# Sandwich layer of attention and a mixture of experts: a reordered head, and centring of the FFN output by an fp32 product

## The edit

The down weights are no longer centred on VectorE. The output of the FFN, which was turned by transposes (a matmul with the identity), is turned by an fp32 product with I - 1/128 instead, which subtracts the mean of the 128 features. The staging area of the down weights moves to chunks 7 and up of the expert weights' buffer, so that the first seven chunks can be loaded before the down weights are split.

The gate weights of a half are turned by one transpose of 32 columns in place of four of 8. In the head, VectorE normalises the second half of batch 0, the copies needed only later are moved behind the upper parts, the value products are moved behind the scores and get their bias by a matmul, statistics of batch 1 are put into waits of the maximum, three FFN steps in place of two stand ahead of the loop, and the gate stands ahead of them. Matmuls whose result is not used (`warm`, `fill`) are added and moved. For batch 1 the key terms come from small matmuls in place of products on GpSimd and a sum on VectorE.

```diff
...
             def spread(f, g):
                 n = NH * f + g
                 sp.wait_ge(wT_ready, n + 1)
-                sp.dma_start(wT_rows[f, g], wT[:, g * HALF:(g + 1) * HALF]).then_inc(wT_stored, 16)
+                sp.dma_start(wT_rows[f, g].rearrange("e (t p) -> (e t) p", p=P), wT[:, g, :]).then_inc(wT_stored, 16)
                 sp.wait_ge(wT_stored, 16 * (n + 1))
                 for c in range(NR):
+                    if n == 0 and c == DOWN_SLOT:
+                        sp.wait_ge(wd_split, 1)
                     if n > 0:
                         sp.wait_ge(u_used, (n - 1) * NR + c + 1)
                     for r0, r1, e in PIECES[c]:
                         sp.dma_start(WS[r0:r1, c, :], wT_rows[f, g, e:e + 1, :].to_broadcast([r1 - r0, HALF])
                                      ).then_inc(ws_loaded[c], 16)
-            sp.wait_ge(wd_split, 1)
             for f in range(NB):
                 spread(f, 0)
                 spread(f, 1)
...
+            pow_attention(0, 0)
             pow_ln1(1, 0)
             pow_ln1(1, 1)
-            pow_attention(0, 0)
-            key_products(1, 0)
-            key_products(1, 1)
+            pow_attention(0, 1)
             pow_ln2(0, 0)
-            pow_attention(0, 1)
-            pool.wait_ge(down_centred, 1)
-            split_down(0, DOWN_CUT)
+            pool.wait_ge(wd_loaded, 48)
+            split_down(0, 2)
             pow_ln2(0, 1)
-            pool.wait_ge(down_centred, 2)
+            split_down(2, DOWN_CUT)
+            pool.wait_ge(wn_ready, 1)
             split_down(DOWN_CUT, NC - 1)
             split_down(NC - 1, NC, LASTC).then_inc(wd_split, 1)
...
+            def warm(n):
+                for _ in range(n):
+                    nc.tensor.matmul(GB[1][:, 0:P], ident[:, :], ident[:, :], start=True, stop=True)
+
+            pe.wait_ge(ident_ready, 1)
+            warm(8)
+            pe.wait_ge(qk_loaded, 16 * 2)
             nc.tensor.transpose(SC[0][:, 0:P], Wqk_s[:, 0, :], ident[:, :])
             nc.tensor.transpose(SC[0][:, P:2 * P], Wqk_s[:, 1, :], ident[:, :]).then_inc(prep_ps, 1)
+            warm(1)
             pe.wait_ge(prep_act, 1)
-            nc.tensor.matmul(GB[0][:, 0:P], WqkT[:, 1, :], WqkT[:, 0, :], start=True, stop=True)
-            nc.tensor.matmul(GB[0][:, P:P + 1], WqkT[:, 0, :], bqk[:, 1:2], start=True, stop=True)
-            nc.tensor.matmul(GB[0][:, P + 1:P + 2], bq_rep[:, :], bqk[:, 1:2], start=True, stop=True)
-            nc.tensor.matmul(GB[0][:, 2 * P:3 * P], bq_rep[:, :], WqkT[:, 1, :], start=True, stop=True
+            nc.tensor.matmul(GB[0][:, 0:P], WqkT[:, 1, :], WqkT[:, 0, :], start=True, stop=True).then_inc(prep_ps, 1)
+            warm(2)
+            pe.wait_ge(small_loaded, 16 * 2)
+            nc.tensor.matmul(GB[2][:, 0:1], WqkT[:, 0, :], bqk[:, 1:2], start=True, stop=True)
+            nc.tensor.matmul(GB[2][:, 2:3], WqkT[:, 1, :], bqk[:, 0:1], start=True, stop=True)
+            pe.wait_ge(prep_act, 2)
+            nc.tensor.matmul(GB[2][:, 1:2], bq_rep[:, :], bqk[:, 1:2], start=True, stop=True)
+            nc.tensor.matmul(GB[2][:, P:2 * P], bq_rep[:, :], WqkT[:, 1, :], start=True, stop=True
                              ).then_inc(prep_ps, 1)
...
-            def values(b, h, alone=False):
-                bank = [GB[2], DB][h] if alone else front_bank(b, h, "values")
-                pe.wait_ge(ylo if b == 1 else klo, NH * b + h + 1)
-                if alone:
+            def bias(h):
+                if h == 0:
+                    pe.wait_ge(key_row, 1)
+                    pe.wait_ge(prep_dve, 1)
+                else:
                     pe.wait_ge(gwT_ready, 1)
-                for t in range(TPH):
+                pe.wait_ge(values_centred, 1)
+                nc.tensor.matmul(value_bank(0, h)[:, :], ones[0:1, :], bv_b[0:1, None, :].to_broadcast([1, TPH, P]),
+                                 start=True, stop=False)
+
+            def values(b, h, tiles=range(TPH)):
+                bank = value_bank(b, h)
+                pe.wait_ge(klo, NH * b + h + 1)
+                if b == 0:
+                    pe.wait_ge(yf_ready, h + 1)
+                for t in tiles:
                     i = h * TPH + t
                     last = nc.tensor.matmul(bank[:, t * P:(t + 1) * P], YF[:, i * P:(i + 1) * P], Wv_s[:, :],
+                                            start=b > 0, stop=b > 0 or t == TPH - 1)
+                if TPH - 1 in tiles:
+                    last.then_inc(v_ps, 1)
+
+            def key_columns(b):
+                pe.wait_ge(v_ev, values_stored(b, 0))
+                pe.wait_ge(yf_ready, NH * (b + 1))
+                for t in range(NT):
+                    last = nc.tensor.matmul(front_bank(b, 0, "columns")[:, t:t + 1], YF[:, t * P:(t + 1) * P], wkbq[:, :],
                                             start=True, stop=True)
-                last.then_inc(v_ps, 1)
+                last.then_inc(column_ps, 1)
...
                 if h == 0 and not alone:
                     pe.wait_ge(out_ready, NH * (b - 1) + 1)
                 if h == 1 and not last and not alone:
-                    pe.wait_ge(v_ev, NH * (b + 1) + 1)
+                    pe.wait_ge(v_ev, values_stored(b + 1, 0))
+                if h == 0 and alone:
+                    pe.wait_ge(lg_ready, 1)
                 if h == 1 and alone:
-                    pe.wait_ge(y2lo, NH * b + 1)
+                    pe.wait_ge(wT_ready, 1)
                 pe.wait_ge(wn_ready, b + 1)
-                for t in range(TPH):
-                    last = nc.tensor.transpose(gate_bank(b, h)[0:NE, t * P:(t + 1) * P], wn[:, h * TPH + t, :], ident[:, :])
-                last.then_inc(wT_ps, 1)
+                nc.tensor.transpose(gate_bank(b, h)[0:NE * TPH, 0:P], wn[:, h, :, :].rearrange("p e t -> p (e t)"), ident[:, :]
+                                    ).then_inc(wT_ps, 1)
...
@@ -711,7 +777,11 @@
                 if b is None and g == 0:
                     pe.wait_ge(wT_ready, NH * f + 1)
                 pe.wait_ge(fo_ev, NH * f + g + 1)
-                transposes(bank, lambda t: OF[:, g, t * P:(t + 1) * P]).then_inc(fT_ps, 1)
+                pe.wait_ge(centring_ready, 1)
+                for t in range(TPH):
+                    last = nc.tensor.matmul(bank[:, t * P:(t + 1) * P], OF[:, g, t * P:(t + 1) * P], centring[:, :],
+                                            start=True, stop=True)
+                last.then_inc(fT_ps, 1)
...
@@ -740,6 +810,9 @@
                         keys(b, 1)
                     if k == 6 and not first:
                         values(b, 1)
+                    if k == HEAD_STEPS and first:
+                        values(b, 1)
+                        key_columns(b)
                     if k == at:
...
@@ -784,45 +857,47 @@
             def fill(n):
                 for _ in range(n):
-                    nc.tensor.matmul(DB[:, :], A_h[:, :], Wg_h[:, 0:HALF], start=True, stop=True)
+                    nc.tensor.matmul(GB[0][:, :], A_h[:, :], Wg_h[:, 0:HALF], start=True, stop=True)
             yT(0, 0)
+            warm(1)
             yT(0, 1)
-            pe.wait_ge(prep_dve, 1)
+            pe.wait_ge(a_lower, 1)
             keys(0, 0)
             keys(0, 1)
+            bias(0)
             pe.wait_ge(identb_ready, 1)
-            pe.wait_ge(values_centred, 1)
-            for u in range(NU):
+            scores(0, 0, alone=True)
+            bias(1)
+            for u in range(1, NU):
                 scores(0, u, alone=True)
-                if u == 5:
-                    values(0, 0, alone=True)
-                if u == 7:
-                    values(0, 1, alone=True)
+            values(0, 0)
             max_row(0)
-            pe.wait_ge(wgu_split, 1)
-            fill(2)
+            values(0, 1, range(2))
             max_all(0)
-            fill(5)
+            values(0, 1, range(2, TPH))
             sum_all(0)
             attend(0, 0)
             attend(0, 1)
+            pe.wait_ge(wgu_split, 1)
+            fill(8)
             yT(1, 0)
-            yT(1, 1)
-            fill(6)
+            fill(8)
             y2T(0, 0)
             keys(1, 0)
-            values(1, 0)
-            keys(1, 1)
-            values(1, 1)
+            fill(2)
+            y2T(0, 1)
+            gate(0, alone=True)
             pe.wait_ge(wgu_split, 2)
             projections(0, 0)
-            y2T(0, 1)
-            fill(4)
-            gate(0, alone=True)
             projections(0, 1)
+            gate_projection(0, 2)
             weightsT(0, 0, alone=True)
+            values(1, 0)
+            yT(1, 1)
+            up_projection(0, 2)
             weightsT(0, 1, alone=True)
+            keys(1, 1)
             body(1, True)
             for b in range(2, NB):
...
+            def yT_upper(b, h):
+                act.wait_ge(yT_ps, NH * b + h + 1)
+                c = slice(h * HALF, (h + 1) * HALF)
```

(219 more changed lines are left out.)

102 lines of the change are left out of this document (65 added, 37 removed).

## The computation

```python
x = x + layernorm(attn(layernorm(x)))
x = x + layernorm(ffn(layernorm(x)))
# attn: causal, one head of 128; the softmax is over the whole score matrix of a batch:
scores = where(causal, q @ k.T / sqrt(128), -1e30)
e = exp(scores - scores.max());  w = e / e.sum();  return w @ v
# ffn: 8 experts of width 176, the best 2 of each token, and a shared expert of width 352:
s = softmax(xf @ gate_w.T);  topw, topi = top_k(s, 2);  topw = topw / (topw.sum() + 1e-20)
y = sum over the chosen e of  w_e * ((silu(xf @ wg[e]) * (xf @ wu[e])) @ wd[e])
return y + (silu(xf @ swg) * (xf @ swu)) @ swd
```

## The kernel as it stood

| | |
|---|---|
| time, median of 3 | 395.92 us (394.83 to 396.49) |
| time of the profiled execution | 393.82 us |
| its span | 392.0 us |
| TensorE (PE) busy | 356.9 us, 91% |
| VectorE (DVE) busy | 259.6 us, 66% |
| ScalarE (ACT) busy | 256.9 us, 66% |
| GpSimd (POOL) busy | 217.9 us, 56% |

### Profiler output for the unedited kernel

How to read it: one execution, slowest core, us unless ns; L and a number is a source line. 1 busy time by engine, 2 the same in 40 slices (tenths; PEclk the granted TensorE clock), 3 DMA queues, 4 the chain that set the end, 5 groups by cost and what they waited for, 6 DMA issues and landing times.

```text
span 392.0 us, 5819 instructions
## 1 busy us (share of the span) xinstructions
PE 356.9 (91%) x1800; PEld 284.9 (73%) x1800; DVE 259.6 (66%) x595; ACT 256.9 (66%) x651; POOL 217.9 (56%) x247
## 2 busy tenths in 40 slices
PE   2887886999999999999999999999999999999992
PEld 2566763768877878768867868767878877887881
DVE  4678566655676794855676894946637884584761
ACT  4764754756698956656699856656697756555651
POOL 4865862512678665312679665411678475666662
PEclk9998998999999999999999999999999999999998
DMA  6910001940210006530220006530220008551000
GB/s 201 263 56 1 1 0 45 254 135 23 69 72 0 2 28 204 131 99 15 78 71 3 27 28 168 154 102 12 80 81 0 28 28 225 177 180 39 28 0 27
DMA packets 27182, 30.74 MB, mean 78 GB/s; under 512 B 3048, under 2 KB 15824, under 8 KB 27152
## 3 DMA queue, kind: packets, MB, share of 16 engines
q1 hardware_dynamic: 26576, 30.24, 26.7%
q10 hardware_dynamic: 576, 0.13, 0.2%
HBM read 28.14 MB, written 2.23 MB: 77 GB/s over the span
## 4 chain that ended last, share of the span: by engine, by line
PE 65%; ACT 13%; DVE 11%; issue 5%; POOL 4%; POOLq 0%; DVEq 0%; ACTq 0%
PE SC L621 8%; PE UB L299 5%; PE GB L299 5%; PE UB L300 5%; PE UB L301 5%; PE GB L301 5%; PE GB L300 5%; PE DB L697 5%; PE DB L700 5%; PE DB L698 4%; ACT OT L851 3%; ACT E L910 3%; PE SC L588 2%; ACT Y L875 2%; PE SC L639 2%
## 5 line engine op out<-in xcount | busy, mean ns | idle before, releaser
L470 POOL TENSOR_TENSOR H_l<-work,H_h 128x512 fp32r<-128x512 f32 (+1 forms) x112 | 144.5, 1292 | 132.2 <-ACT H_h L935 114.3
L935 ACT ACTIVATE H_h<-work 128x512 fp32r<-128x512 f32 (+1 forms) x112 | 70.3, 628 | 19.9 <-DVE work L1282 16.1
L1269 DVE TENSOR_TENSOR work<-UB,WS 128x512 f32<-128x512 f32 x88 | 60.4, 687 | 32.1 <-PE UB L301 30.3
L941 ACT ACTIVATE GB<-GB 128x512 f32<-128x512 f32 x88 | 51.4, 588 | 30.1 <-PE GB L301 29.5
L1282 DVE TENSOR_TENSOR work<-work,GB 128x512 f32<-128x512 f32 x88 | 60.4, 687 | 7.1 <-issue 4.3
L299 PE MATMUL GB<-Y_h,Wg_h 128*128 128x512 f32 (+1 forms) x112 | 47.9, 428 | 0.9 <-DVE wT L1260 0.9
L299 PE MATMUL UB<-Y_h,Wu_h 128*128 128x512 f32 (+1 forms) x112 | 45.1, 403 | 2.5 <-DVE work L1284 1.7
L697 PE MATMUL DB<-H_h,Wd_h 128*128 128x512 f32 (+1 forms) x112 | 45.1, 403 | 0.5 <-ACT OF L949 0.5
L301 PE MATMUL GB<-Y_h,Wg_l 128*128 128x512 f32 (+1 forms) x112 | 44.8, 400 | 0.0
L700 PE MATMUL DB<-H_l,Wd_h 128*128 128x512 f32 (+1 forms) x112 | 44.2, 395 | 0.4 <-POOL H_l L470 0.4
L300 PE MATMUL GB<-Y_l,Wg_h 128*128 128x512 f32 (+1 forms) x112 | 44.5, 397 | 0.0
(11 more groups left out here) (224 smaller groups left out, 666.9 us busy)
## 6 DMA issues: line engine op xcount, KB each, us to landing
WS<-wT_rows SPq DMA_DIRECT2D x32, 256.0 KB, 4.0
WS<-wT_rows SPq DMA_DIRECT2D x16, 224.0 KB, 4.1
WS<-wT_rows SPq DMA_DIRECT2D x16, 192.0 KB, 3.7
WS<-wT_rows SPq DMA_DIRECT2D x16, 160.0 KB, 3.9
WS<-wT_rows SPq DMA_DIRECT2D x16, 128.0 KB, 4.1
out<-X SPq DMA_DIRECT2D x8, 256.0 KB, 2.3
X<-in_L_attn_x SPq DMA_DIRECT2D x3, 512.0 KB, 5.3
WS<-wT_rows SPq DMA_DIRECT2D x16, 96.0 KB, 3.4
```

Of the source, the lines that this page charges most:

```text
L470: nc.gpsimd.tensor_tensor(H_l[0:r, q, :], H[0:r, q, :], H_h[0:r, q, :].bitcast(F32), ALU.subtract).then_inc(lo_ready, 1)
L935: nc.scalar.activation(H_h[0:r, k % RING, :], H[0:r, k % RING, :], ACT.Copy).then_inc(hi_ready, 1)
L941: nc.scalar.activation(GB[s % 3][:, :], GB[s % 3][:, :], ACT.Silu).then_inc(s_ready, 1)
L1269: v.tensor_tensor(TU[:, s % 2, :], UB[s % 2][:, :], WS[:, w, :], ALU.mult).then_inc(u_used, 1)
```

## On the chip

The edit hardly moved the run time (-0.43%).

The changed kernel took 393.94 us (median of 20 executions, 391.69 to 398.79) beside 394.55 us for the kernel before (median of 20, 392.94 to 396.81). The ratio is 0.9957, 95% interval 0.9937 to 0.9976, that is 1.7 us less; ratios and differences between kernels leave out the executions that a lower clock lengthened, so they are not those of the two medians. The forecast was 387 us. The profiled execution took 394.41 us and its span is 392.5 us.

What follows compares the result with a forecast made beforehand. Chains over all engines were taken to bound the head, TensorE's own work the time after about 65 us. About 9.3 us saved in the head and net +1 us in the loop gave -8.3 us: 387 us, range 381 to 393.

Steps and rivals of the forecast that it cites:

- 9.3 us from the head: Ahead of the loop, where chains over all engines set the time: four items, 1.65 + 2.6 + 2.1 + 2.9 us, claimed as saved.
- The chain up to the gate: In the head, before the gate: three savings of 1.65, 2.6 and 2.1 us, together 6.35 us.
- the first norm on VectorE: Head, batch 0: VectorE takes the norm's second half, which took 1.65 us on ScalarE; 1.65 us saved.
- TensorE's wait for epsilon: Head: batch 1's statistics no longer stand ahead of the epsilon TensorE waited for; 2.6 us saved.
- the split of the down weights: Head, second norm: the lower parts, 2.10 us on GpSimd, move largely behind that norm; 2.1 us saved.
- FFN steps in the wait for the gate weights: Head: FFN steps fill TensorE's wait for the gate weights; its 2.9 us counted as saved.
- The 2 or 3 us of values taken out from between the scores: Value work moved from between the scores: 2 or 3 us, taken to return as key columns and fills, so left out.
- The loop: Behind the head: two changes to TensorE's work nearly cancel, +3.7 and -2.7 us, net +1 us.
- the product that centres the FFN output: Loop, TensorE: four fp32 products replace transposes, about 0.47 us more, eight times; +3.7 us.
- turning the gate weights: Loop, TensorE: three of four transposes of 0.15 us dropped, six times; -2.7 us.
- The strongest way to a slower kernel: Loop start: TensorE idles for expert weights and down split while the products' 3.7 us stay; about 398 us, slower chance 0.06.

## Looking back

### Why the prediction was wrong

The forecast was 8.3 us less: 9.3 us from the head (the part ahead of the loop that runs the FFN beside the next batch's attention) and 1 us given back in the loop. Measured were 1.7 us less. The main cause: the head did shorten its chain by 7 us up to the first FFN product (57.30 us for 64.52), but 6.6 us of that were spent before the first down product (69.90 us for 70.51), because TensorE then had to wait for and to do work of batch 1 that the old head had done ahead of its gate, while the chain ran on other engines.

- **The chain up to the gate: right.** Three terms were forecast, 1.65 us from the first norm on VectorE, 2.6 us from TensorE's wait for epsilon and 2.1 us from the split of the down weights, together 6.35 us. The gate ended 7.0 us earlier (its maximum starts at 51.26 us for 58.27). By parts this holds only roughly: the first weighted values start 5.3 us earlier (30.46 us for 35.73), where the first two terms make 4.25 (the wait for epsilon went, and one of 1.2 us for a softmax sum came); from there to the start of the gate another 1.9 us were won, for the split's 2.1.
- **FFN steps in the wait for the gate weights: this step failed.** The 2.9 us that TensorE waited for the gate weights were counted as won in full, as if an earlier first product were an earlier loop. TensorE does the FFN steps in that wait now, but the old head had used its earlier waits for the keys and values of batch 1. In the new order the transposes, keys and values of the second half (3.1 us with the end of the first values) and the key columns (1.7 us) stand behind the gate, and TensorE waits 2.9 us for those keys. The keys wait for two things that come late: VectorE makes the lower part of their input at 60.57 us, behind the gate weights, an FFN product and the values, and ScalarE a full copy at 61.20. With these keys moved behind the products of FFN step 3, the values and key columns a step later and nothing left out, the kernel took 390.3 us, 2.5 us less than the change, a ratio of 0.9893 to the kernel before; part of that can be the clock, as the matmuls behind the shorter wait also came every 0.23 us in place of 0.43.
- **"The 2 or 3 us of values taken out from between the scores come back as key columns and fills, so I leave them out": this term was put at nothing, and failed too.** Set off against each other by guess, they hid 3.1 us of work that had only changed its place and 1.7 us of key columns, which are new on TensorE. Making one key column of eight brought the first down product 1.3 us earlier in the trace, though in the time its effect is near what can be told (0.9934).
- **The loop: right in its sum, by luck in its terms.** +1 us was forecast, as +3.7 for the product that centres the FFN output and -2.7 for turning the gate weights. From the first attention of the loop to the end the kernel before took 298.6 us and the changed one 299.8, so +1.2. With the product alone put into the kernel before it took 301.5, and with transposes put back into the changed kernel (which leaves the centring out) 296.8. So the product cost 2.9 to 3.0 us of time for 8.5 - 4.8 = 3.7 us of busy time, and all else in that stretch gave 1.7 to 1.8. The gate weights were over-sized because the one wide transpose that is left takes 0.27 us, not 0.15: 1.6 - 3.6 = -2.0 us of busy time. The two errors cancelled. Over all executions the kernel before became 3.7 us slower with the product alone (1.0095), and the changed kernel 2.8 us faster with transposes (0.9885); the 3.7 is not the forecast's 3.7, as in the trace part of that run's loss lies ahead of the loop. Each fp32 product appears as two matmul records and takes 8.5/32 = 0.27 us where a transpose took 0.15. The Trainium skill (FP8 and Floating Point Precision, TensorE Precision Notes) says that true fp32 takes four passes through the array; the trace shows two records for each product and does not show passes.
- **Centring on VectorE** was not counted as a gain, and none was seen: with it removed from the kernel before, the product put in and the order of the head left alone, TensorE's waits ahead of the loop stayed the same (2.9 us and 0.9 us for the gate weights).
- **The strongest way to a slower kernel**, a loop whose first steps for the chosen experts wait for the expert weights and the down split, did not come true as put: TensorE had no such wait up to the first attention. But its outline did, a TensorE that stands idle ahead of the loop while the product's price stays. The wait of 2.9 us was for ScalarE's copy behind the first norm of batch 1.

The two parts of the change, taken apart by the runs: all of it but the product (the new head and the fewer transposes of the gate weights) makes the kernel before 4.5 us faster with transposes (0.9885; the centring is left out), and 5.4 us with the product on both sides (0.9957/1.0095 = 0.986); the product takes 2.8 to 3.7 us of that back. With three edits together (those keys later, transposes in place of the product, and one key column of eight) two of six executions took 384.3 and 385.0 us, 8.5 us less than the change, so the places of loss are not one limit.

What stays open is how much the clock takes in the head. Between the first FFN product and the first down product it is little: nine matmuls came there every 0.43 us in place of 0.23, and seven before, so about 2 x 0.2 = 0.4 us of the 6.6 lost. Eleven matmuls without use in the 2.9 us wait kept the matmuls behind it at 0.23 us; in that trace still 5.3 us of the lead at the gate were lost up to the first down product (7.9 us at 50.39, 2.6 at 67.94), and the kernel did not become faster (ratio 0.9969, interval 0.9937 to 1.0002). But the executions of the changed kernel fall into groups: eight spans of 389.9 to 390.3 us at a mean granted clock of 0.979 to 0.985, six of 392.4 to 393.0 at 0.975 to 0.979. The trace read here is one of the latter. With the new head and the product, the stretch from the first attention to the end took 299.8 or 299.9 us in all four traces, the changed kernel's and those with the keys later, with one key column and with the filled wait. So executions differ in the head, and in the quickest of the changed kernel the first attention would start at about 389.9 - 299.8 = 90.1 us (an estimate), 3.3 us earlier than before and not 0.7. Even those keep well under half of the 9.3 us forecast.

### What to carry to other kernels

When a chain ahead of a loop is shortened, follow it to the first instruction of the loop that the bound engine can run only once, and list what that engine must still do until there; waits that vanish may have been the place where other work was done for nothing. A transpose on the bound engine that becomes a product is priced by its busy time, and most of the price came due here (2.9 to 3.0 us of 3.7), while the work taken from an engine that waited anyway gave nothing. A sum that comes out right does not show that its terms are right: here two errors of 0.7 to 1 us cancelled.

### What was not expected of the hardware

TensorE's clock fell while TensorE was busy. In the stretch from 18 to 21 us the granted clock was 0.50 after the change and 1.00 before, although TensorE was busy for 3.00 us of 3.00 in both, and after the change also from 15 to 18 us, where it made, among others, a product of one row that sets the bias (at 16.55 us). Before first, then two rows of after:

```profile
18.00:21.00 3.00, 3.00 (x21) 2.54 (x21) 2.29 (x6) 2.67 (x10) 3.00 (x6) 1.00 0.18 51
```

```profile
15.00:18.00 3.00, 3.00 (x10) 1.27 (x9) 2.17 (x4) 1.01 (x4) 2.92 (x7) 0.97 1.08 273
18.00:21.00 3.00, 3.00 (x14) 2.50 (x13) 1.27 (x3) 1.50 (x7) 2.55 (x4) 0.50 0.18 53
```

(Columns: stretch, us; busy time and count of PE, PEld, DVE, ACT, POOL; granted clock; DMA share; GB/s.) It fell again from 51 to 54 us, with 3.00 us busy of 3.00, right behind the gate's 16 matmul records of 8 columns; ahead of those TensorE had waited for 0.7 us:

```profile
48.00:51.00 3.00, 2.31 (x20) 2.08 (x20) 0.69 (x1) 2.44 (x5) 1.19 (x2) 1.00 0.02 5
51.00:54.00 3.00, 3.00 (x11) 2.37 (x12) 2.32 (x11) 2.20 (x4) 0.00 (x0) 0.66 0.00 0
```

The spacing of the matmuls in the chain agrees: 0.23 us at 51.56 and 51.79 us, 0.43 from 52.38 on. Of the two levels, 1.2 and 2.4 GHz, a matmul of 512 columns every 0.43 us is the lower and every 0.23 us the higher. In the first part of the head the spacing is the surer sign: the first large products ran at 0.43 us in both kernels, in the one before also where the record shows 1.00 (12 to 15 us). The Trainium skill (TensorE: Matmul & The Clock Gate, What's actually happening) says that the slow state is the default and that activity releases it. The keys behind the wait of 2.9 us agree with it: 0.43 us each behind the idle wait, 0.23 us behind the filled one. The lower clock of the busy stretches is not explained by it.

Some small instructions of VectorE took far longer while GpSimd split weights. These two lie within GpSimd's six subtractions of 30.11 to 34.20 us, which took 0.68 us each, and the same two come again for the other half:

```profile
32.22 0.69 DVE L1232 TENSOR_TENSOR vs_x<-st_x 128x4 f32<-128x4 f32 x1
32.95 0.65 DVE L1233 SCALAR_TENSOR_TENSOR dif_x<-dif_x 128x4 f32<-128x4 f32 x1
...
36.91 0.16 DVE L1232 TENSOR_TENSOR vs_x<-st_x 128x4 f32<-128x4 f32 x1
37.11 0.16 DVE L1233 SCALAR_TENSOR_TENSOR dif_x<-dif_x 128x4 f32<-128x4 f32 x1
```

They took 0.69 and 0.65 us, and 0.16 us each about 5 us later. Others beside the subtractions took 0.15 us even so, and that GpSimd is the cause was not tested.
